# Edge counting with unrolled key tiles, spans spread by TensorE, and the sums over relations moved inside it

### Which function is being tuned?

```python
edge_index = jnp.stack([src, dst])
x = x + gat(layernorm(x), src, dst)                    # 12 heads, edges without relation
x = x + moe(layernorm(x))                              # 8 experts, 2 chosen
x = x + rgat(layernorm(x), edge_index, edge_type_3)    # two layers, 3 relations
x = x + mixed(layernorm(x))                            # attention of picked tokens, layer norm, feed forward
...
# inside gat and rgat, over the edges of each destination:
m = jax.ops.segment_max(alpha, dst, num_segments=n_nodes)
e = jnp.exp(alpha - m[dst])
z = jax.ops.segment_sum(e, dst, num_segments=n_nodes)
```

### Which lines change?

The spans of the edge tiles are multiplied with an identity and spread to the 30 partitions by one TensorE matmul with ones, and the ranges come to one partition in the same way; both round trips through DRAM go. The loop over key tiles is written out, with the loop over edge tiles kept inside. Each key tile takes at least four edge tiles: the first two use buffers 0 and 1, the loop uses buffers 2 and 3. The first product of a key tile starts its PSUM sums, in place of three matmuls with zeros. ScalarE makes the mask with Relu, now as +1e30 where there is no edge, so that the merge takes the minimum and the users subtract. Every three key tiles VectorE adds the counts over the relations and merges the masks, and the stage `merge_edges` goes. The statistics of three of the layer norms are computed in the stages that produce their input.

```diff
 def count_edges(g, x, src, dst, etype):
...
     with ExitStack() as ctx:
+        GROUP = 3 * TP
         edges_i = sb("edges_i", [EH, 3, 2, TP], I32)
         edges_f = sb("edges_f", [EH, 3, 2, TP], F32)
         key_f = sb("key_f", [EH, 2, TP], F32)
...
+        span = sb("span", [EH, 4], F32)
+        span_diag = sb("span_diag", [EH, 4, EH], F32)
+        ones = sb("count_ones", [EH, KT], F32)
+        srcT = sb("srcT", [TP, ET + 4], F32)
+        keyT = sb("keyT", [TP, ET + 4], F32)
         tile_no = sb("tile_no", [KT, ET], F32)
         hits = sb("hits", [KT, 2, ET], F32)
...
+        range_f = sb("range_f", [KT, 3], F32)
+        range_diag = sb("range_diag", [KT, KT, 3], F32)
+        ranges = sb("ranges", [1, 3 * KT], I32)
         number = sb("number", [TP, KEYS], U16)
...
+        far_value = sb("far_value", [TP, 1], F32)
+        src_hot = [sb(f"src_hot{u}", [TP, N], BF16) for u in range(4)]
+        key_hot = [sb(f"key_hot{u}", [TP, TP], BF16) for u in range(4)]
         far = [sb(f"far{b}", [TP, N], BF16) for b in range(2)]
+        counts = [sb(f"counts{i}", [TP, NT, GROUP], U16) for i in range(2)]
+        masks = [sb(f"masks{i}", [TP, R, N], BF16) for i in range(2)]
         sums = [s.ps(f"sums{b}", [TP, 3, 512]) for b in range(2)]
         turned = [s.ps(f"turned{b}", [TP, 512]) for b in range(2)]
         sums_flat = [x[:, :, :].rearrange("p a b -> p (a b)") for x in sums]
...
+        def bound(engine, k, item):
+            low, high = ((0, ET - 1), (4, ET + 3), (4, ET))[item]
+            return engine.value_load(ranges[0:1, k * 3 + item:k * 3 + item + 1], min_val=low, max_val=high)
...
+            def send_counts(n):
+                sp.wait_ge(turned_copied, 9 * n + 9)
+                for a, e in SPLIT:
+                    sp.dma_start(g.counts_dram[a:e, :, n * GROUP:(n + 1) * GROUP], counts[n % 2][a:e, :, :]
+                                 ).then_inc(counts_out[n % 2], 16)
+            def load_masks(n):
+                for k in range(3 * n + 1, 3 * n + 3):
+                    sp.wait_ge(far_out[k % 2], k // 2 * 32 + 32)
+                if n >= 2:
+                    sp.wait_ge(merged, n - 1)
+                for a, e in SPLIT:
+                    sp.dma_start(masks[n % 2][a:e, :, :], g.far_dram[n * GROUP + a * R:n * GROUP + e * R, :]
+                                 .rearrange("(d r) s -> d r s", r=R)).then_inc(masks_in[n % 2], 16)
+            for k in range(KT):
+                sp.wait_ge(far_done, k + 1)
+                for a, e in SPLIT:
+                    sp.dma_start(g.far_dram[k * TP + a:k * TP + e, :], far[k % 2][a:e, :]).then_inc(far_out[k % 2], 16)
+                if k % 3 == 0 and k:
+                    send_counts(k // 3 - 1)
+                if k % 3 == 1 and k > 1:
+                    load_masks(k // 3 - 1)
+            send_counts(KT // 3 - 1)
+            load_masks(KT // 3 - 1)
             sp.wait_ge(x_in, 48)
+            for i in range(2):
+                sp.wait_ge(counts_out[i], KT // 6 * 32)
...
             dve.tensor_copy(keyT[:, 0:ET], turned[1][:, 0:ET]).then_inc(columns_done, 1)
...
+            spans = sums_flat[0][0:KT, 0:2 * ET].rearrange("k (i t) -> k i t", i=2)
+            dve.wait_ge(spans_spread, 1)
+            dve.wait_ge(numbers, 6)
             link(dve.scalar_tensor_tensor(out=hits[:, 0, :], in0=spans[:, 1, :], scalar=first_key[:, 0:1],
                                           in1=tile_no[:, :], op0=ALU.is_ge, op1=ALU.mult))
...
+            dve.tensor_copy(ranges[:, :], sums_flat[1][0:1, 0:3 * KT]).then_inc(ranges_kept, 1)
             dve.wait_ge(columns_done, 2)
...
+            dve.wait_ge(ranges_kept, 1)
+            dve.wait_ge(wide_numbers, 3)
             turn = dve.alloc_register("hot_turn")
             dve.reg_mov(turn, 1)
...
+            lo, hi = bound(dve, 0, 0), bound(dve, 0, 1)
+            def make_hot(u, k, t):
+                dve.tensor_scalar(src_hot[u][:, :], number[:, 0:N], srcT[:, bass.ds(t, 1)], None, op0=ALU.is_equal)
+                dve.tensor_scalar(key_hot[u][:, :], number[:, k * TP:(k + 1) * TP], keyT[:, bass.ds(t, 1)], None,
+                                  op0=ALU.is_equal).then_inc(hot_ready[u], 1)
+            def merge(n):
+                dve.wait_ge(turned_copied, 9 * n + 9)
+                by_rel = counts[n % 2][:, :, :].rearrange("p t (d r) -> p r t d", r=R)
+                into = g.counts_u[:, :, n * TP:(n + 1) * TP]
+                link(dve.tensor_tensor(into, by_rel[:, 0, :, :], by_rel[:, 1, :, :], op=ALU.add))
+                dve.tensor_tensor(into, into, by_rel[:, 2, :, :], op=ALU.add).then_inc(summed, 1)
+                dve.wait_ge(masks_in[n % 2], n // 2 * 32 + 32)
+                link(dve.tensor_tensor(g.far_u[:, n, :], masks[n % 2][:, 0, :], masks[n % 2][:, 1, :], op=ALU.min))
+                dve.tensor_tensor(g.far_u[:, n, :], g.far_u[:, n, :], masks[n % 2][:, 2, :],
+                                  op=ALU.min).then_inc(merged, 1)
+            for k in range(KT):
+                following = []
+                for u in range(2):
+                    if k:
+                        dve.wait_ge(hot_used[u], k)
+                    make_hot(u, k, lo + u)
+                    if k + 1 < KT:
+                        following.append(bound(dve, k + 1, u))
+                with dve.Fori(lo + 2, hi, 2) as t:
                     for u in range(2):
...
+                        dve.wait_ge(hot_used[2 + u], turn)
+                        make_hot(2 + u, k, t + u)
                     dve.reg_add(turn, turn, 1)
...
+                lo, hi = following or (None, None)
+                if k % 3 == 2 and k > 2:
+                    merge(k // 3 - 1)
+            merge(KT // 3 - 1)
+            dve.wait_ge(merged, KT // 3)
+            dve.wait_ge(summed, KT // 3)
...
+            pe.wait_ge(numbers, 6)
+            pe.matmul(sums_flat[0][0:KT, 0:2 * ET], ones[:, :], span_diag[:, :, :].rearrange("p i q -> p (i q)"),
+                      start=True, stop=True).then_inc(spans_spread, 1)
+            pe.wait_ge(range_done, 1)
+            pe.matmul(sums_flat[1][0:1, 0:3 * KT], ones[0:KT, 0:1], range_diag[:, :, :].rearrange("p k i -> p (k i)"),
+                      start=True, stop=True).then_inc(ranges_spread, 1)
             pe.wait_ge(columns_done, 2)
...
+            pe.wait_ge(ranges_kept, 1)
+            pe.wait_ge(wide_numbers, 3)
+            for u in range(2):
+                pe.nop().then_inc(hot_used[2 + u], 1)
             turn = pe.alloc_register("sum_turn")
             pe.reg_mov(turn, 1)
...
+            tiles = bound(pe, 0, 2)
+            def add_hot(b, u, start):
                 for k in range(3):
                     w = min(512, N - 512 * k)
...
+                    last = pe.matmul(sums_flat[b][:, 512 * k:512 * k + w], key_hot[u][:, :],
+                                     src_hot[u][:, 512 * k:512 * k + w], start=start, stop=False,
+                                     skip_group_check=True)
+                last.then_inc(hot_used[u], 1)
+            def turn_counts(k, parts):
+                pe.wait_ge(sums_copied, k + 1)
+                for j in parts:
+                    n = 3 * k + j
+                    s0, s1 = groups[j]
+                    if n >= 2:
+                        pe.wait_ge(turned_copied, n - 1)
+                    for s in range(s0, s1):
+                        last = pe.transpose(turned[n % 2][:, (s - s0) * TP:(s - s0 + 1) * TP],
+                                            cnt[k % 2][:, s * TP:(s + 1) * TP], g.ident[0:TP, 0:TP])
+                    last.then_inc(turned_done, 1)
+            for k in range(KT):
+                b = k % 2
+                for u in range(2):
+                    pe.wait_ge(hot_ready[u], k + 1)
+                    add_hot(b, u, u == 0)
+                if k:
+                    turn_counts(k - 1, (0, 1))
+                following = bound(pe, k + 1, 2) if k + 1 < KT else None
+                with pe.Fori(2, tiles, 2):
                     for u in range(2):
...
+                        pe.wait_ge(hot_ready[2 + u], turn)
+                        add_hot(b, 2 + u, False)
                     pe.reg_add(turn, turn, 1)
                 pe.matmul(sums_flat[b][:, 0:1], zeros[:, 0:TP], zeros[:, 0:1], start=False, stop=True,
                           skip_group_check=True).then_inc(sums_done, 1)
...
+                tiles = following
+                if k:
+                    turn_counts(k - 1, (2,))
+            turn_counts(KT - 1, (0, 1, 2))
         @block.scalar
...
+            act.wait_ge(wide_numbers, 3)
+            def keep_turned(k, parts):
+                n, at = divmod(k, 3)
+                if n >= 2 and at == 0 and parts[0] == 0:
+                    act.wait_ge(counts_out[n % 2], (n // 2) * 32)
+                    act.wait_ge(summed, n - 1)
+                for j in parts:
+                    s0, s1 = groups[j]
+                    act.wait_ge(turned_done, 3 * k + j + 1)
```

(178 more changed lines are left out.)

55 lines of the change are left out of this document (6 added, 49 removed).

### Where does the old version spend its time?

One profiled execution on the slowest core, in us unless ns is written; L12 is line 12 of the kernel. 1 busy time (PEld: TensorE's weight loads), 2 busy tenths in 40 slices (PEclk: granted clock), 3 DMA queues, 4 the chain that ended last, 5 costly groups with the idle time before them and its releaser, 6 DMA issues. The chain is left out here.

```text
span 3543.9 us, 37256 instructions
## 1 busy us (share of the span) xinstructions
PE 2816.2 (79%) x12998; PEld 2112.1 (60%) x12999; DVE 2105.9 (59%) x3257; ACT 1252.1 (35%) x1688; POOL 311.8 (9%) x147
## 2 busy tenths in 40 slices
PE   4774587588854993999599997895899779998869
PEld 2442487232333892655599997895788645565544
DVE  4555479899962555693489995711666863114351
ACT  0232221788830001011489883122555510003210
POOL 0000000000014783000000000510000000000001
PEclk9997755799975996899799996897999879999959
DMA  1114243611004553541633321525433511000021
GB/s 51 32 39 171 76 141 108 233 44 44 29 27 108 211 173 114 189 165 68 169 97 89 93 79 59 181 94 155 127 94 94 164 39 54 27 27 1 1 78 45
DMA packets 154080, 335.73 MB, mean 95 GB/s; under 512 B 27596, under 2 KB 79868, under 8 KB 152426
## 3 DMA queue, kind: packets, MB, share of 16 engines
q1 hardware_dynamic: 106546, 218.20, 19.5%
q10 hardware_dynamic: 38432, 100.22, 8.7%
q0 software_dynamic: 8960, 15.41, 1.6%
HBM read 250.82 MB, written 82.91 MB: 94 GB/s over the span
## 5 line engine op out<-in xcount | busy, mean ns | idle before, releaser
L1189 PE MATMUL rg1a_acc<-rg1a_values,rg1a_high 125*125 125x193 f32 x2400 | 407.5, 334 | 62.5 <-DMA rg1a_values<-values_dram 37.0
L1189 PEld LDWEIGHTS rg1a_acc<-rg1a_values,rg1a_high 125*125 125x125 f32 x2400 | 402.7, 192 | 67.5 <-DMA rg1a_values<-values_dram 39.7
L1362 PE MATMUL gat_acc<-far_u,gat_ft 125*65 125x512 f32 x720 | 287.1, 540 | 76.2 <-DVE far_u L1426 75.8
L1238 DVE TENSOR_TENSOR rg1a_high<-rg1a_high,rg1a_lowb 125x625 f32<-125x625 f32 x240 | 194.3, 810 | 144.6 <-ACT rg1a_lowb L1214 126.9
L1362 PEld LDWEIGHTS gat_acc<-far_u,gat_ft 125*65 125x65 f32 x720 | 94.2, 142 | 265.4 <-issue 170.8
L1849 PE MATMUL rg2a_acc<-rg2a_value_part,rg2a_wts_part 125*125 125x512 f32 x600 | 207.9, 347 | 54.0 <-DVE rg2a_wts_part L1611 44.5
L985 PE MATMUL rg_out<-rg_w,rg_hT 128*125 128x384 f32 x720 | 234.0, 489 | 0.0
L1213 ACT ACTIVATE rg1a_high<-rg1a_rows,rg_ks 125x625 f32<-125x625 f32 x240 | 196.3, 818 | 80.2 <-PE rg1a_acc L1189 57.2
L1850 PE MATMUL rg2a_acc<-rg2a_value_part,rg2a_wts_part 125*125 125x512 f32 x600 | 208.3, 347 | 0.0
L1851 PE MATMUL rg2a_acc<-rg2a_value_part,rg2a_wts_part 125*125 125x512 f32 x600 | 206.2, 344 | 0.0
L985 PEld LDWEIGHTS rg_out<-rg_w,rg_hT 128*125 128x125 f32 x720 | 136.0, 189 | 97.7 <-issue 1.5
(11 more groups left out here) (427 smaller groups left out, 5368.4 us busy)
## 6 DMA issues: line engine op xcount, KB each, us to landing
rg2a_values<-values_dram SPq DMA_DIRECT2D x90, 384.0 KB, 3.1
rg1a_values<-values_dram SPq DMA_DIRECT2D x240, 96.0 KB, 1.9
rg_mask<-far_dram SPq DMA_DIRECT2D x60, 312.5 KB, 3.4
moe_raw<-in_L_ffn_w SPq DMA_DIRECT2D x16, 1152.0 KB, 6.7
gat_rows<-rows_dram SPq DMA_DIRECT2D x12, 1250.0 KB, 5.8
rg1a_rows<-rows_dram SPq DMA_DIRECT2D x24, 625.0 KB, 6.4
relw_chunk<-in_L_gnn_W ACTq DMA_DIRECT2D x36, 384.0 KB, 3.1
sorted_dram<-gat_zeros SPq DMA_DIRECT2D x30, 384.0 KB, 9.4
```

The source lines that it names most:

```text
L1189: last = pe.matmul(tile_of(u, d), wts[i % HB][:, d * TP:(d + 1) * TP], stream[i % 4][:, :], start=first and d % per_bank == 0, stop=final, ...
L1238: dve.tensor_tensor(high[i % HB][:, 0:w], high[i % HB][:, 0:w], lowb[i % LB][:, 0:w], op=ALU.max).then_inc(max_done, 1)
L1362: last = pe.matmul(acc[h % 2][0:WIDTH, b, 0:c1 - c0], ft[:, t, h, :], wts[i % HB][:, c0:c1], start=(t == 0), stop=(t == NT - 1))
```

### How fast was the old version?

| what | value |
|---|---|
| time, median of 3 runs | 3552.05 us (3550.73 to 3575.64) |
| profiled execution: its own time | 3545.7 us |
| profiled execution: span in the trace | 3543.9 us |
| granted TensorE clock, mean | 0.87 |
| PE busy | 2816.2 us (79%) |
| DVE busy | 2105.9 us (59%) |
| ACT busy | 1252.1 us (35%) |
| first one-hot row / last copy of sums / first layer norm statistics | 36.67 / 317.11 / 376.78 us from the start |

### What was predicted before the run?

The prediction placed the change in the first 377 us, where VectorE feeds TensorE, and in three normalizations; front 20 + count 16 + tail 46 + statistics 15 = 97 us saved gave 3455 us, forecast as 3450, range 3408 to 3485.

### What happened to the run time?

Change in run time: -1.6%.

The changed kernel takes 3498.81 us (median of 4 runs, 3487.37 to 3511.79) against 3551.39 us before (four runs as well): ratio 0.9835, 95% interval 0.9804 to 0.9866, so about 53 to 59 us less. The forecast was 3450 us, with a range of 3408 to 3485.

The account below looks back on a forecast made before the run.

Parts of the forecast that it names:

- the count: Edge-tile loop from 36.7 to 318 us: about 48 us saved per-key-tile, 32 us given back to merges, net 16 us saved.
- nine of them stall it for about 3.5 us each, giving 32 us back: Count: sums over relations, moved onto the VectorE that feeds TensorE, stall it nine times, costing 32 us.
- Front, up to the first one-hot row: Kernel start: replacing two DRAM round trips by matmuls and a copy brings the first row near 16 us, saving about 20.
- Work of the merges: Count: VectorE's sums over relations, 2 x 1.46 and 2 x 0.81 us ten times, give 32 us back.
- Overhead per key tile: Count: written-out key tiles with two more buffers cut 3.8 us per key tile to about 2.2, saving near 48 us.
- Tail: Last copy of sums to first statistics: 59.7 us shrink to some 14 us, 46 us saved.
- Statistics: Three layer norms: 9.3 us of statistics leave each; 15 us counted, not 28, as VectorE is nearly full in two stages.
- strongest case for a slower kernel: Count: instruction waits at 30 written-out loops add 118 us, ending near 3570 us; slower by over 1% given 0.02.

### Why was the prediction wrong?

**Main cause.** The kernel became 53 us faster and not 101 us as forecast, above all because the count (from the first one-hot row to the last copy of sums) became 12.8 us longer where 16 us less were forecast: 29 of the missing us. Some 6 us are missing in the tail behind it, and some 14 us behind the first statistics (see below). VectorE, which feeds TensorE with one-hot rows, now also merges the masks every three key tiles, and in eight merges it stands 51.7 us for a load that is issued between 0.8 us before and 5.6 us after VectorE gets to the merge, and needs about 7 us. TensorE starves for 8.7 to 11.3 us each time. With the mask merge put two key tiles later, all work kept, the count fell from 293.2 to 228.0 us and the kernel took 3427.4 us, and 3431.9 us when it was measured once more. With only the load issued one key tile earlier the count was 253.4 us and the kernel took 3458.2 us. The prediction's step that failed is "nine of them stall it for about 3.5 us each, giving 32 us back": it priced the merge by its arithmetic and left out the wait for its input, although a wait of 7.98 us for the first load of masks stood in the trace of the kernel before. The diff gives the place: the load of tiles 3n to 3n+2 is issued behind the mask of tile 3n+4, and VectorE merges right after its rows for tile 3n+5.

The Trainium skill, page "DMA: Bandwidth & Descriptors", section "Rules for kernel authors", says to issue a DMA early, compute, and wait on its semaphore late. The runs agree: an earlier load is worth 39.8 us of the count (293.2 to 253.4), a later wait 65.2 us. The earlier load took 38.1 us of waits off VectorE, about what the count gained; the later wait took off 47.3 us, and the other 18 us are not taken apart: the clock has a part in them (last section), and so may the split of the merge in two shorter pieces, which came with it.

**Front, up to the first one-hot row: right.** 20 us were forecast from the two round trips through DRAM and 21.0 us came; the first one-hot row was forecast near 16 us and came at 15.70 us.

**Work of the merges: about right in sum.** 32 us were counted. With the mask merge later, leaving out 18.2 us of VectorE's work in eight merges shortened the count by 18.8 us. If the other half costs the same per us, eight merges of 4.54 us cost about 36 us; the second half wasn't tried.

**Overhead per key tile: priced too high.** The forecast cut what a key tile costs beside its edge tiles from 3.8 to 2.2 us. An estimate from the runs: the count with the mask merge later is 228 us; less 167 us (206 edge tiles at 0.81 us, as before the change) and about 36 us for the merges, 25 us are left for 30 key tiles, some 0.8 us each. TensorE's groups in the count bear it out, before the change:

```profile
L365 PE MATMUL turned<-ident,cnt 125*125 125x125 f32 x290 | 48.1, 298 | 47.2 <-issue 37.5 <-ACT counts L383 9.7
...
L341 PE MATMUL sums<-zeros 125*125 125x512 bf16 (+1 forms) x90 | 24.7, 391 | 30.8 <-issue 30.7
```

and after it:

```profile
L362 PE MATMUL turned<-ident,cnt 125*125 125x125 f32 x290 | 51.4, 315 | 12.9 <-ACT cnt L416 12.9
```

The matmuls with zeros are gone with 24.7 us of work and 30.8 us of idle time ahead of them, and the idle time ahead of the transposes fell by 34.3 us: 90 us in all, 3.0 us per key tile where 1.6 were forecast. This term was some 40 us better than forecast and hid a part of the 65 us that the late load costs: by these estimates 265 us forecast (281 before - 48 for the overhead + 32 for the merges) + 65 + 4 for the merges - 41 here gives the 293 us measured.

**Tail: 14 us were forecast, 19.3 us came.** One load and one merge were counted behind the last copy of sums. But two loads of masks follow one another there, each issued late as in the count; VectorE waits 10.16 and then 4.16 us. The saving was 40.3 and not 46 us.

**Statistics: 15 us forecast, 15.6 us where they stand, not seen in the whole.** Three layer norms lose the 9.3 us of statistics at their start. VectorE's timeline before the last layer norm, in the changed kernel:

```profile
3346.45 0.94 DVE L2763 TENSOR_TENSOR mixed_z<-mixed_z,att_score 125x768 f32<-125x768 f32 x1
3347.31 1.93 DVE L590 BATCH_NORM_STATS2 row_stats<-mixed_z 125x6 f32<-125x384 f32 x4
...
3354.69 0.68 DVE L482 TENSOR_SCALAR n<-mixed_z,n_ln_mean_var,n_ln_std_inv 125x768 f32<-125x768 f32 x1 [2.54 <-DMA n_ln_affine<-in_L_ffn_b]
```

From the start of the last add to the first normalized row it is 8.2 us, against 14.4 us before (3389.6 to 3404.0): 6.2 us saved. In the norm ahead of the attention the same stretch went from 13.2 to 9.5 us, 3.7 us saved. From the first add of the combine to the aggregation in the next norm it went from 42.6 to 36.9 us, 5.7 us saved. None of the three gives the full 9.3 us. At the two norms with gain and bias the load of these, which the long statistics used to hide, now ends last: 2.54 and 3.38 us of waiting. In the combine VectorE became full, and its adds ran over 33.5 us instead of 31.7. The second relation layer took its statistics in at no cost: its product ran over 358.6 us against 358.2. The forecast took 13 us off for a VectorE that is nearly full in two stages; a VectorE that became full showed in one of them, and the waits for gain and bias at two norms, which it didn't name, took about 6 us. That the number came out right is in part luck. With all three put back the same three stretches took 13.5, 13.5 and 41.2 us, 13.6 us more than in the changed kernel, and the kernel took 3509.3 us, 10.5 us more, with overlapping intervals.

**What stays open.** The parts add up to 21.0 - 12.8 + 40.3 + 15.6 = 64 us, and the span fell by 49.9 us. The rest, some 14 us, lies in two stages in which the change touches only the use of the mask (subtracted instead of added; these 120 instructions of the GAT layer took 165.8 us before and after). The GAT layer, from aggregation to aggregation, took 645.1 us before, 650.9 after, and between 645.9 and 651.8 us in the next four kernels, which share its code; that range is as wide as the difference, so it is taken as scatter. The product of the first relation layer ran over 447.5 us before, 456.0 after and 450.5 to 457.6 us in all later kernels, so it is a little longer throughout. In the changed kernel TensorE's waits for the loads of values there rose from 37.0 to 42.4 us and its work from 407.5 to 410.5 us; why, wasn't tried.

The forecast's strongest case for a slower kernel, 118 us of waits for instructions at 30 written-out loops, didn't come: TensorE's rows show 1.4 us of issue before its products in the whole count, VectorE's 12.4 us against 33.3 before.

### What carries over to other kernels?

When work moves onto an engine that feeds the bottleneck, price its input as well as its arithmetic: find in the diff which event issues the load, what lands before it in the same list, and when the engine comes to wait. A merge that waits for DRAM belongs one or two steps behind its load; the work was the same, and 65 us depended on where it stood. A long piece of work that is moved away may have hidden a load (here the gain and bias of two norms): issuing that load earlier too is the next thing to try; no run here did.

### What did the runs show of the hardware?

A starving TensorE also lost its clock here. Busy time in windows of the changed kernel around one of the eight merges, in which VectorE waits for the load of masks until 266.6 us (columns: stretch, its length, busy us and count of PE, PEld, DVE, ACT and POOL, granted clock, DMA share, GB/s):

```profile
254.00:258.00 4.00, 3.21 (x22) 2.22 (x20) 3.18 (x6) 3.21 (x5) 0.00 (x0) 1.00 0.92 256
258.00:262.00 4.00, 0.42 (x5) 0.23 (x2) 0.98 (x1) 1.93 (x3) 0.00 (x0) 1.00 0.80 174
262.00:266.00 4.00, 0.00 (x0) 0.00 (x0) 0.00 (x0) 0.00 (x0) 0.00 (x0) 0.63 0.54 161
266.00:270.00 4.00, 1.06 (x3) 0.67 (x4) 3.32 (x7) 0.00 (x0) 0.00 (x0) 0.50 0.00 0
```

The granted clock goes from 1.00 (2.4 GHz) to 0.50 (1.2 GHz) while TensorE waits, and the first six products behind the wait take 2.34 us, where six took 1.22 us a few us later, at 1.00:

```profile
277.23 1.22 PE L348 MATMUL sums<-src_hot,key_hot 125*125 125x512 bf16 x6
```

The Trainium skill, page "TensorE: Matmul & The Clock Gate", section "What's actually happening", gives 1.2 GHz for an engine that has been idle; by that rule, the trace agrees. The slower clock is a part of what each of the eight waits cost: behind each of them the first six products took 2.34 us. The whole count before the change, in the changed kernel and with the mask merge later:

```profile
36.70:318.00 281.30, 210.12 (x1028) 125.88 (x1028) 160.48 (x441) 75.01 (x117) 0.00 (x0) 0.96 0.10 32
15.70:309.00 293.30, 185.04 (x938) 120.82 (x938) 174.85 (x446) 110.56 (x147) 0.00 (x0) 0.85 0.32 85
15.70:245.00 229.30, 177.29 (x939) 113.69 (x939) 173.84 (x446) 111.05 (x148) 0.00 (x0) 0.96 0.40 111
```

The granted clock of the count fell from 0.96 to 0.85 with the waits and came back to 0.96 without them, and TensorE's busy time was 7.8 us shorter for the same work.

The load of one group of masks (125 partitions in two DMAs of 820.3 and 95.2 KB) took 6.6 to 8.4 us in the changed kernel from issue to the merge that waited for it, and 6.4 us in the tail of the kernel with the later mask merge. Before the change the first load of the merge stage, 128 partitions in one DMA of 937.5 KB, was landed after 4.6 us. Whether the split or the neighbours on the queue make the difference wasn't tried.
